# Five engine programs in a new order, and the load of r half a period after its store

## What was changed

The lists of all five engines are put in another order. SyncE stores r of a sequence at the head of a step and loads it back near the end of the same step; the weights of blocks 0 and 1 are loaded right behind the store of the routing weights and those of blocks 2 to 7 in the next step. The load of x for sequence 0 stands ahead of all, and the one of sequence 1 no longer stands behind a load of r. The expert blocks 5 and 6 move into the later step, the ten blocks use the three banks in another order, the gate, the feed-forward, y and the two branches use other banks of the three, and their waits follow. The semaphores of the transfers of x, r and the result are split by ring slot. One step is added at the end of every list.

```diff
                 def store_r(s):
                     if not live(s):
                         return
                     wait(sp, s_stat, s + 1)
                     sp.dma_start(r_dram[s:s + 1, :].rearrange("o (j p) -> p (o j)", p=P),
-                                 r_one[:, s * TILES:(s + 1) * TILES], allow_slow_non_contiguous=True).then_inc(s_rst, 16)
+                                 r_one[:, s * TILES:(s + 1) * TILES], allow_slow_non_contiguous=True).then_inc(s_rst[s % 2], 16)
 
                 def spread_r(s):
                     if not live(s):
                         return
-                    wait(sp, s_rst, 16 * (s + 1))
+                    wait(sp, s_rst[s % 2], 16 * (s // 2 + 1))
                     wait(sp, s_fr, 2 * (s - 1))
-                    sp.dma_start(r_all[s % 2], r_dram[s:s + 1, :].broadcast_to([P, T])).then_inc(s_r, 16)
+                    sp.dma_start(r_all[s % 2], r_dram[s:s + 1, :].broadcast_to([P, T])).then_inc(s_r[s % 2], 16)
...
                 def body(i):
-                    spread(i - 2, 7)
-                    store_comb(i - 1)
-                    store_r(i + 1)
-                    spread(i - 1, 0)
-                    spread_r(i + 1)
-                    spread(i - 1, 1)
+                    store_r(i)
+                    store(i - 3)
                     spread(i - 1, 2)
                     spread(i - 1, 3)
                     spread(i - 1, 4)
                     spread(i - 1, 5)
-                    load(i + 2)
-                    store(i - 2)
                     spread(i - 1, 6)
-
-                for i in range(-2, -1):
-                    body(i)
+                    if i + 2 != 0:
+                        load(i + 2)
+                    spread(i - 1, 7)
+                    spread_r(i)
+                    store_comb(i)
+                    spread(i, 0)
+                    spread(i, 1)
+
+                load(0)
                 sp.dma_start(w_raw[:, FF * P:SHARED * P], w_up[:, FF * P:SHARED * P]).then_inc(s_wff, 16)
                 sp.dma_start(w_raw[:, SHARED * P:], w_up[:, SHARED * P:]).then_inc(s_wlate, 16)
                 sp.dma_start(w_dn[:, :], w_down).then_inc(s_wdn, 16)
-                for i in range(-1, NB + 2):
+                for i in range(-2, NB + 3):
                     body(i)
-                sp.wait_ge(s_out, 16 * NB)
+                for i in range(2):
+                    sp.wait_ge(s_out[i], 16 * NB // 2)
...
-                    bank = (R, R, R + 2, R, R + 1, R + 1, R + 2, R + 1, R + 2, R)[k]
+                    bank = (R, R, R + 1, R + 2, R, R + 1, R + 2, R, R + 1, R + 2)[k]
...
                 def body(i):
                     transpose_x(i)
                     outputs_of_chunks(i - 1)
                     outputs_of_states(i - 1)
-                    block_down(i - 2, 4)
+                    block_up(i - 2, 5)
+                    block_up(i - 2, 6)
                     block_up(i - 2, 7)
                     project_k(i)
+                    project_v_gate(i)
+                    block_down(i - 2, 3)
+                    project_q(i)
+                    block_down(i - 2, 4)
                     block_up(i - 2, 8)
-                    block_up(i - 2, 9)
-                    project_v_gate(i)
-                    project_q(i)
                     block_down(i - 2, 5)
-                    project_branches(i - 2)
+                    weights_by_expert(i - 1)
                     k_by_rows(i)
                     block_down(i - 2, 6)
-                    weights_by_expert(i - 1)
+                    project_branches(i - 2)
+                    feed_forward_up(i - 1, 0)
+                    block_up(i - 2, 9)
+                    block_down(i - 2, 7)
                     block_up(i - 1, 0)
-                    block_down(i - 2, 7)
-                    feed_forward_up(i - 1, 0)
+                    feed_forward_up(i - 1, 1)
                     state_updates(i)
                     block_down(i - 2, 8)
-                    feed_forward_up(i - 1, 1)
-                    block_up(i - 1, 1)
                     project_gate(i - 1)
                     block_down(i - 2, 9)
+                    scores(i)
+                    block_up(i - 1, 1)
                     block_up(i - 1, 2)
                     block_up(i - 1, 3)
+                    block_down(i - 1, 0)
                     block_up(i - 1, 4)
-                    scores(i)
-                    block_down(i - 1, 0)
-                    product_by_rows(i - 2)
                     block_down(i - 1, 1)
                     transpose_y(i - 1)
                     block_down(i - 1, 2)
-                    block_up(i - 1, 5)
-                    block_down(i - 1, 3)
-                    block_up(i - 1, 6)
-
-                for i in range(-2, NB + 2):
+                    product_by_rows(i - 2)
+
+                for i in range(-2, NB + 3):
                     body(i)
...
                 def body(i):
                     x_high(i)
+                    x_channels(i)
+                    keep_y(i - 1)
+                    block_silu(i - 2, 5)
                     block_silu(i - 2, 6)
-                    keep_y(i - 1)
-                    square_y(i - 1)
                     block_silu(i - 2, 7)
-                    block_silu(i - 2, 8)
-                    block_silu(i - 2, 9)
+                    gelu(i - 2)
                     gate_scores(i)
                     rows_of_v(i)
+                    block_silu(i - 2, 8)
+                    square_y(i - 1)
+                    weights_by_expert(i - 1)
+                    expand_v(i, 0)
+                    expand_v(i, 1)
+                    rows_of_k(i)
+                    block_silu(i - 2, 9)
                     deviations(i - 1)
-                    expand_v(i, 0)
-                    rows_of_k(i)
-                    weights_by_expert(i - 1)
                     block_silu(i - 1, 0)
-                    expand_v(i, 1)
-                    expand_v(i, 2)
-                    block_silu(i - 1, 1)
                     gate_silu(i - 1)
                     silu_of_sum(i - 2)
+                    block_silu(i - 1, 1)
                     block_silu(i - 1, 2)
                     block_silu(i - 1, 3)
+                    expand_v(i, 2)
                     block_silu(i - 1, 4)
                     expand_v(i, 3)
-                    gelu(i - 1)
                     y_channels(i - 1)
-                    block_silu(i - 1, 5)
-                    x_channels(i + 1)
...
                 def body(i):
                     x_low(i)
+                    mark_experts(i - 1)
+                    combine_weights(i - 1)
+                    weight_hidden(i - 2, 5)
+                    cosine_k(i)
+                    swap_k(i)
+                    if i + 1 != 0:
+                        statistics(i + 1)
+                    cosine_q(i)
                     weight_hidden(i - 2, 6)
-                    combine_weights(i - 1)
-                    variances(i - 1)
-                    cosine_k(i)
+                    pair_sums(i)
                     weight_hidden(i - 2, 7)
-                    swap_k(i)
-                    statistics(i + 1)
-                    cosine_q(i)
-                    pair_sums(i)
+                    expand_k(i, 0)
+                    swap_q(i)
                     group_scores(i)
                     weight_hidden(i - 2, 8)
-                    weight_hidden(i - 2, 9)
+                    variances(i - 1)
+                    expand_k(i, 1)
                     add_branches(i - 2)
-                    swap_q(i)
-                    largest_groups(i)
-                    expand_k(i, 0)
-                    expand_k(i, 1)
-                    inverse_deviations(i - 1)
                     scale_ff(i - 1, 0)
                     expand_k(i, 2)
+                    expand_k(i, 3)
+                    weight_hidden(i - 2, 9)
+                    mask_updates(i)
+                    inverse_deviations(i - 1)
+                    largest_groups(i)
                     scale_ff(i - 1, 1)
-                    expand_k(i, 3)
-                    mask_updates(i)
                     mark_groups(i)
-                    keep_groups(i)
+                    mask_scores(i, 0)
+                    mask_scores(i, 1)
+                    mask_scores(i, 2)
                     weight_hidden(i - 1, 2)
                     weight_hidden(i - 1, 3)
-                    mask_scores(i, 0)
+                    mask_scores(i, 3)
                     weight_hidden(i - 1, 4)
+                    carry_states(i)
+                    keep_groups(i)
                     residual(i - 2)
-                    mask_scores(i, 1)
-                    mask_scores(i, 2)
-                    mask_scores(i, 3)
-                    carry_states(i)
                     largest_experts(i)
-                    weight_hidden(i - 1, 5)
-                    mark_experts(i)
-
-                for i in range(-2, -1):
-                    body(i)
+
```

(84 more changed lines are left out.)

8 lines of the change are left out of this document (3 added, 5 removed).

## The program it belongs to

```python
xn = _layernorm(x)
# attention branch: x is xn here
nrm = sqrt(sum(x * x, -1)) * C ** -0.5
x_ = x / max(nrm, 1e-8) * rms_w          # 1 / nrm is called r in the kernel
q, k, v, ff = split(x_ @ w_qkvff.T)      # 128, 128, 128 and 256 columns
q, k = xpos(q), xpos(k)
y = (q @ k.T * hd ** -0.5 * decay_mask) @ v     # 16 heads of 8
y = groupnorm(y) * gn_w + gn_b
y = silu(x @ w_gated.T + b_gated) * y
s = x + gelu(ff) @ w_ff.T + y @ w_proj.T + b_proj
# expert branch: 16 experts of 64, the best 4 in the best 2 of 4 groups, and a shared one of 256
combine = route(sigmoid(x @ gate_weight.T))
g = silu(sum_e combine[:, e] * (silu(x @ up[e]) @ down[e]) + silu(x @ shared_up) @ shared_down)
x = x_in + s * g
```

## Where the time went without the edit

| | before |
|---|---|
| median of 3 runs | 709.47 us (699.75 to 715.07) |
| profiled execution, its own time | 710.55 us |
| span of its profile | 708.8 us |
| TensorE busy, matmuls | 597.5 us, 84% |
| VectorE busy | 395.1 us, 56% |
| ScalarE busy | 399.6 us, 56% |
| GpSimd busy | 290.1 us, 41% |
| mean granted TensorE clock | 0.908 |
| packets of SyncE's queue, share of 16 DMA engines | 26.8% |

### One profiled run, no edit

One profiled execution on the slowest core, in us unless ns is written; L12 is line 12 of the kernel. 1 busy time (PEld: TensorE's weight loads), 2 busy tenths in 40 slices (PEclk: granted clock), 3 DMA queues, 4 the chain that ended last, 5 costly groups with the idle time before them and its releaser, 6 DMA issues.

```text
span 708.8 us, 23348 instructions
## 1 busy us (share of the span) xinstructions
PE 597.5 (84%) x9648; PEld 413.2 (58%) x9648; DVE 395.1 (56%) x1224; ACT 399.6 (56%) x757; POOL 290.1 (41%) x476
## 2 busy tenths in 40 slices
PE   0466699996998989898997978989798878979996
PEld 0354466664666756665674655667465556646763
DVE  2336375765646465573655736475574736657732
ACT  1515458483755747474583745658384744837662
POOL 5446327171633617263270633527063531713211
PEclk9998889999989889797897989999898997989998
DMA  5010420406051140505106050231606041051331
GB/s 202 31 32 5 95 57 19 151 6 163 5 123 44 49 121 18 150 6 118 49 14 156 19 131 20 56 114 8 162 12 157 5 114 53 19 135 33 108 98 54
DMA packets 49994, 51.53 MB, mean 73 GB/s; under 512 B 13920, under 2 KB 30608, under 8 KB 49888
## 3 DMA queue, kind: packets, MB, share of 16 engines
q1 hardware_dynamic: 49072, 48.42, 26.8%
q10 hardware_dynamic: 576, 1.25, 0.5%
q0 software_dynamic: 240, 0.37, 0.2%
HBM read 45.27 MB, written 4.75 MB: 71 GB/s over the span
## 4 chain that ended last, share of the span: by engine, by line
PE 41%; DMA 23%; POOL 14%; issue 14%; DVE 3%; ACT 2%; SPq 2%; POOLq 0%; ACTq 0%; DVEq 0%
PE banks L495 12%; DMA spread_w<-comb_dram 12%; PE banks L295 11%; DMA r_dram<-r_one 10%; PE banks L301 4%; PE banks L376 4%; PE banks L403 3%; PE banks L389 3%; POOL rstd L1044 2%; POOL k_sin L1072 2%; POOL k_t L1080 2%; POOL r_one L1053 2%; PE banks L447 1%; SPq L250 1%; DVE hidden L854 1%
## 5 line engine op out<-in xcount | busy, mean ns | idle before, releaser
L495 PE MATMUL banks<-hidden,w_dn 128*128 128x512 f32 x320 | 191.5, 685 | 1.4 <-issue 1.4
L854 DVE TENSOR_TENSOR hidden<-banks,spread_w 128x512 f32<-128x512 f32 x128 | 86.6, 685 | 148.3 <-DMA spread_w<-comb_dram 135.4
L295 PE MATMUL banks<-x_hi,w_hi 128*128 128x512 f32 x240 | 146.2, 609 | 4.1 <-DVE x_lo L751 2.2
L661 ACT ACTIVATE banks<-banks 128x512 f32<-128x512 f32 x128 | 74.7, 585 | 50.5 <-PE banks L295 43.3
L295 PE MATMUL banks<-x_lo,w_hi 128*128 128x512 f32 x240 | 101.2, 422 | 0.0
L295 PE MATMUL banks<-x_hi,w_lo 128*128 128x512 f32 x240 | 100.1, 417 | 0.0
L376 PE MATMUL banks<-q_t,k_heads 32*128 32x32 f32 x2048 | 71.6, 289 | 10.9 <-POOL q_t L1093 5.6
L376 PEld LDWEIGHTS banks<-q_t,k_heads 32*128 32x128 f32 x2048 | 68.7, 205 | 17.5 <-issue 16.8
L607 ACT COPY v_heads<-v_rows 32x128 f32<-32x128 f32 x256 | 75.3, 294 | 3.4
L1121 POOL TENSOR_TENSOR y_gated<-gated,y_t 128x512 f32<-128x512 f32 x16 | 21.0, 1312 | 128.1 <-issue 116.5
L295 PEld LDWEIGHTS banks<-x_hi,w_hi 128*128 128x128 f32 x240 | 49.8, 207 | 38.9 <-issue 28.8
(11 more groups left out here) (120 smaller groups left out, 1022.4 us busy)
## 6 DMA issues: line engine op xcount, KB each, us to landing
spread_w<-comb_dram SPq DMA_DIRECT2D x256, 128.0 KB, 4.3
x_in<-x SPq DMA_DIRECT2D x16, 256.0 KB
r_all<-r_dram SPq DMA_DIRECT2D x16, 256.0 KB, 6.0
out<-result SPq DMA_DIRECT2D x16, 256.0 KB
rope<-t_rope ACTq DMA_DIRECT2D x2, 512.0 KB, 10.3
w_dn<-w_down SPq DMA_DIRECT2D x1, 832.0 KB, 11.3
w_raw<-w_up SPq DMA_DIRECT2D x1, 640.0 KB, 7.7
comb_dram<-comb_t SPq DMA_DIRECT2D x16, 32.0 KB, 1.6
```

The source lines that it names most:

```text
L295: last = nc.tensor.matmul(banks[:, bank, :], w[a][:, block * P:(block + 1) * P], xs[c], start=i == 0, stop=i == 2)
L495: nc.tensor.matmul(banks[:, O, :], w_dn[:, at:at + P], hidden[k % N_HIDDEN], start=k == 0, stop=k == N_BLK - 1).then_inc(s_dn, 1)
L661: nc.scalar.activation(bank, bank, ACT.Silu).then_inc(s_sil, 1)
L854: nc.vector.tensor_tensor(hidden[k % N_HIDDEN], banks[:, (R, R, R + 2, R, R + 1, R + 1, R + 2, R + 1, R + 2, R)[k], :], spread_w[m], ALU.m ...
```

## On the chip

Change in run time: +6.8%.

The changed kernel takes 755.65 us (median of four runs, 746.66 to 762.07) beside 710.21 for the kernel before (the three runs above and a fourth): a ratio of 1.068, with a 95% interval of 1.043 to 1.094. The kernel is slower, where 650 us had been forecast.

What follows compares the result with a forecast made beforehand. The prediction took TensorE, busy 84% of the span, to bound the kernel. From 709.5 us it took 52 for stall and clock and 9 for the start, and added 2 for the drain: 650 us, range 627 to 678.

Steps and rivals of the forecast that it cites:

- the weights' lateness: Expert weights reach VectorE late in each sequence: VectorE waits 135.4 us in all for them, TensorE 35.4 us for VectorE.
- The credit: TensorE's gain per sequence: 3.5 us credited of 4.7 (about 2.2 stall, 2.5 low clock), 15 x 3.5 = 52 us.
- Why the weights were late: On SyncE, weight loads stand behind its wait for the store of r to land: store at 360.48, load at 370.32.
- The forecast's way to a slower result: New in-order lists bring waits every period: 4.7 us regained, 6 us new waits and clock, about 730 us; chance slower 0.05.
- For the start: At the start, second load of x no longer behind r's round trip, which held GpSimd and TensorE's scores; 9 us credited.
- For the drain: At the end, five expert blocks instead of three remain for the last pass, costing about 2 us.

## Afterwards

### Why the prediction was wrong

**The main cause.** The change moved the store of r from 0.3 us behind the start of TensorE's state updates to 1.1 us ahead of it. The store writes 512 elements of 4 bytes in 528 small packets and lands 7.9 us after its issue even with the queues to itself. Issued just ahead of TensorE's groups of 128 small matmuls, it makes them halt in the middle more often and for longer, and with that the granted clock falls (mean 0.848 beside 0.908 before). With the changed order of all engines kept and only this store moved to 12.8 us ahead of the states, the kernel took 654.5 us beside 700.3 for the kernel before (0.937); with the store left where the change puts it, the ratio is 1.068, measured on another chip. Leaving the later stores out altogether gave 0.939. The store of the result, which the change puts right behind it, stayed in its place in both, so it is not the cause. So this one transfer of 2 KB per sequence turns a gain of 6% into a loss of 7%.

**What the prediction left out: the step that failed.** The prediction moved the store of r as a thing that costs nothing where it is issued, and gave no reason; its sum had no term for what the store does to others, so the cost of the new place stood at nothing. This term is the difference between the changed kernel and the one with the store early: 44.6 - 37.5 = 7.1 us a sequence, 2.7 of idle time (5.1 to 2.4) and 4.4 of clock (6.7 to 2.3). The two traces come from two chips; scaled by the kernel before on each (710.2 and 700.3 us) the 37.5 is 38.1 and the term an estimated 6.5 us. The idle time is for the most part 12.8 us inside the scores, 8.4 ahead of expert blocks and 6.5 of the scores waiting for VectorE's masked updates, in all of the changed kernel; with the store early none of the three is left. The clock fell with the halts: 0.50 (1.2 GHz) from 365.2 to 368.6 us of the changed kernel, right behind a gap of 1.45 us inside the state updates, against 1.00 from 360 to 364. That the store's place costs this clock is shown by the kernel with the store early; that every fall comes from a halt is not: one came 0.75 us ahead of one.

**That the weights' lateness would go: right.** VectorE's 135.4 us of waiting for them and TensorE's 35.4 us of waiting for VectorE are gone after the change. The credit was 3.5 us a sequence; with the store out of the way the sequences take 37.5 us instead of 41.6, 4.1 us less, or an estimated 3.6 when scaled for the chip.

**Why the weights were late: wrong in good part.** The prediction blamed SyncE, which waited for the store of r to land before it issued the next weights. In the changed kernel that wait is empty, as forecast. But with that wait alone taken out of the kernel before, VectorE still waited 112.6 us for weights and the ratio was 0.976: the wait was the smaller half. In that kernel twelve weight transfers went out within 10 us behind the store, and for 8 us the queues moved 10 GB/s, beside 206 and 182 GB/s for such a burst with the store out of the way. So it is the store itself, and not the wait, that mostly holds the weights behind it. The credit came out at about its size for a reason that was only in part the forecast one. Why such a store holds what follows stays open.

**The forecast's way to a slower result** (about 730 us) had the direction and a fair size, 6 us of new waits and clock a sequence, but another cause: waits between the new in-order lists. Those lists were not at fault. They are the same in the kernel that took 654.5 us. With the scores moved three blocks later, as before the change, the ratio was still 1.028. Of what the forecast named, the feed-forward stood ahead of the scores, and GpSimd's statistics ahead of q, in the old lists too.

**The ends.** For the start 9 us were credited; the second sequence's transposes came at 39.10 instead of 47.77 us, 8.7 us earlier. The size came out in part by luck: the scores' wait for GpSimd, 5.6 us before, did not go but is 8.9 us in two waits, and the first sequence's transposes already came 5.1 us earlier (14.31 instead of 19.45). For the drain 2 us were charged. From the sixteenth sequence's transposes to the end it takes 77.6 us before, 93.1 in the changed kernel and 86.0 in the kernel with the store early, so that term was at least 8.4, too small by a factor of four.

**What holds the matmuls.** The state updates, the scores and the outputs of the states have no semaphore wait inside, and the place of the gap walks: in three successive sequences of the changed kernel (timeline of TensorE, outputs of the states)

```profile
345.38 0.95 PE L405 MATMUL banks<-states,q_t 32*32 32x32 f32 x77 [1.68 <-issue]
...
388.47 0.68 PE L405 MATMUL banks<-states,q_t 32*32 32x32 f32 x48 [2.07 <-issue]
...
431.79 0.34 PE L405 MATMUL banks<-states,q_t 32*32 32x32 f32 x19 [1.77 <-issue]
```

77, 48 and 19 of the 120 matmuls are left behind it, 29 fewer each time. A place that moves by a fixed number of instructions points to the instruction stream, not to data. The profile of the changed kernel counts 76 packets and 1.25 MB on a queue of instructions, 16.4 KB each. The Trainium skill, "Runtime: NRT & Kernel Launch", section "Instruction fetch mechanics", says that an engine's instructions are refilled in blocks of 16 KiB, 256 instructions, over a DMA queue; the packets agree. And the gaps end with these packets: each of the fifteen gaps of over 0.8 us in the outputs of the states of the changed kernel ends 1.3 to 1.5 us behind the end of one. The same section of the Trainium skill calls the cost of crossing a block mostly hidden. Here it isn't: 1.68 us in the outputs of the states at 343.7 us, where from 342 to 346 us no other packet started on any queue, and 9.03 us in one group behind the store of r when most of the weights were left out (in the longer of that kernel's two executions). In that gap no packet of instructions started for the first 4.5 us; the one that came then took 3.0 us. A packet can be longer behind the store, as in the kernel before (view of its DMA, 358 to 359 and 362 to 363 us, 1 us each; the store was issued at 360.48):

```profile
q8 instruction: 1, 0.02, 7.2%
...
q8 instruction: 1, 0.02, 21.7%
```

7.2 and 21.7% of 16 engines' 1 us are 1.15 us ahead of the store and 3.5 us behind it. In that sequence nothing stopped for it: the states had begun 0.3 us before the store, and the scores came only 7 us later. The late start weighs more: with SyncE's burst held until the scores were done no packet took over 1.5 us, and a gap of 5.40 us was left in which none started for the first 2.2. That the store delays the refill fits all of this and stays an inference: no row tells whether a packet was asked for late or served late.

### What to carry to other kernels

A transfer is not free because nobody waits for it. In this kernel, for some 8 us behind a store of single elements the transfers behind it hardly moved, packets of instructions came late, and dense runs of small instructions halted; here it helped to put the store over long instructions. To reshape it so that it writes few long runs is the other thing to try; no run here shows it. When a stretch shows gaps inside a group that has no wait ("issue"), look at what the DMA queues carry there, and try the change of place of a transfer with all else kept. And price a moved transfer twice: for the one that waited for it, and for those that it now runs beside.

### What the runs showed of the hardware

- The size of a transfer says little of its weight: 15 stores of 2 KB left out (0.04 of 51.53 MB) took the kernel from a ratio of 1.068 to 0.939, while 31.5 MB of weights left out, with the store still close ahead of the states, gained nothing. Each store has 528 packets. The Trainium skill, "DMA: Bandwidth & Descriptors", "Rules for kernel authors", says that a strided last dimension becomes one descriptor per element; 528 packets for 512 elements agree with it.
- The same bytes took SyncE's queue 26.8% of 16 engines' 708.8 us before (190 us), 31.3% of 744.9 (233 us) in the changed kernel, and 24.6% of 647.2 (159 us of engine time) with the store early: transfers beside such a store take longer themselves.
- A burst of weights by itself did little to the small matmuls: with the store moved away a group of scores ran in 3.77 us and without a gap beside 182 to 206 GB/s, at a granted clock of 1.00. Behind the store, the changed kernel's queues moved 17 GB/s at 61% busy (364 to 368 us).
- A halt for instructions needs no other traffic: 1.68 us in a group of 120 small matmuls, while the one packet on all queues was 16 KB of instructions. It ends 1.3 to 1.5 us behind the end of that packet, and so do the other fourteen of its kind in the changed kernel.
